# Moving a shared expert, deepening a tile loop and separating attention buffers in a two-layer kernel

**Trace summary.** How to read it: one execution, slowest core, us unless ns; L and a number is a source line. 1 busy time by engine, 2 the same in 40 slices (tenths; PEclk the granted TensorE clock), 3 DMA queues, 4 the chain that set the end, 5 groups by cost and what they waited for, 6 DMA issues and landing times. The chain is left out here.

```text
span 3216.1 us, 55934 instructions
## 1 busy us (share of the span) xinstructions
PE 2382.7 (74%) x19162; PEld 1274.4 (40%) x19163; DVE 1498.8 (47%) x3138; ACT 1270.0 (39%) x2404; POOL 331.8 (10%) x348
## 2 busy tenths in 40 slices
PE   2788822664768887879554768787887599999996
PEld 1444501443334444445332522222222555666653
DVE  2766630222377877778732236565654321111124
ACT  0233201221336766667562335464655412333320
POOL 0000034002211001110000210000000070000025
PEclk9889966998879988889786879999999599999998
DMA  8200012222564445644435552122220033111114
GB/s 226 75 0 0 0 46 90 86 85 72 170 139 118 91 91 124 140 96 100 99 69 174 155 138 57 53 63 53 63 56 12 10 119 122 46 44 44 46 57 135
DMA packets 301719, 270.39 MB, mean 84 GB/s; under 512 B 143696, under 2 KB 273888, under 8 KB 299488
## 3 DMA queue, kind: packets, MB, share of 16 engines
q1 hardware_dynamic: 288864, 233.25, 27.3%
q0 software_dynamic: 12672, 34.62, 3.8%
HBM read 145.44 MB, written 122.19 MB: 83 GB/s over the span
## 5 line engine op out<-in xcount | busy, mean ns | idle before, releaser
L2477 DVE TENSOR_REDUCE R<-PS 128x1 f32<-128x512 f32 x512 | 322.5, 684 | 167.6 <-PE PS L1383 161.2
L1877 ACT ACTIVATE R<-PS 128x512 f32<-128x512 f32 x512 | 276.4, 592 | 206.4 <-PE PS L1397 204.8
L1535 PE MATMUL PS<-EXP,R 128*128 x576 | 272.6, 596 | 0.0
L1383 PE MATMUL PS<-EXP 96*128 96x512 bf16 x512 | 192.6, 419 | 85.5 <-DVE R L2477 57.4
L2625 DVE TENSOR_TENSOR R<-R,PS 128x512 f32<-128x512 f32 x72 | 49.5, 687 | 369.2 <-PE PS L1535 369.2
L1700 ACT ACTIVATE EXP<-PS 32x512 f32<-32x512 f32 x256 | 150.5, 588 | 133.5 <-PE PS L1231 131.2
L1691 ACT ACTIVATE EXP<-PS 32x512 f32<-32x512 f32 x256 | 150.3, 587 | 95.0 <-PE PS L1210 92.7
L1397 PE MATMUL PS<-EXP 97*128 97x512 bf16 x512 | 159.8, 399 | 24.2 <-DMA EXP<-R 22.6
L1055 PE MATMUL PS<-EXP,WA 128*128 128x512 f32 x320 | 143.8, 598 | 3.9 <-DVE EXP L2208 3.9
L1383 PEld LDWEIGHTS PS<-EXP 96*128 96x128 bf16 x512 | 46.1, 99 | 253.9 <-DVE R L2477 188.2
L1406 PE MATMUL PS<-R,EXP 128*32 128x512 f32 x1024 | 143.2, 632 | 2.8 <-ACT R L1877 2.7
(11 more groups left out here) (333 smaller groups left out, 4184.0 us busy)
## 6 DMA issues: line engine op xcount, KB each, us to landing
EXP<-stack SPq DMA_DIRECT2D x384, 64.0 KB, 2.2
R<-xs SPq DMA_DIRECT2D x152, 128.0 KB, 2.0
ys<-R SPq DMA_DIRECT2D x152, 128.0 KB, 1.7
stack<-EXP SPq DMA_DIRECT2D x64, 192.0 KB, 2.7
xs<-WA SPq DMA_DIRECT2D x5, 2048.0 KB, 16.1
xs<-WA SPq DMA_DIRECT2D x4, 2304.0 KB, 17.3
qkv<-EXP SPq DMA_DIRECT2D x32, 256.0 KB, 4.2
R<-qkv SPq DMA_DIRECT2D x16, 512.0 KB, 8.6
```

The lines of the kernel that those rows point to most:

```text
L1383: nc.tensor.matmul(PS[:, s % 2, :], lhsT=q[0:SROWS, 0, hh, qt * P:qt * P + P], rhs=q[0:SROWS, 1, hh, :], start=True, stop=True).then_inc(m ...
L1535: last = nc.tensor.matmul(PS[:, bank, :], lhsT=XST[u][:, h, :], rhs=w[:, bass.ds(e, 1), h, :].rearrange("p e n -> p (e n)"), start=h == 0, ...
L1877: act.activation(PT[kt % 2][:, hh, :], PS[:, 3 + hh, :], ACT.Exp, scale=DH ** -0.5)\
L2477: dve.tensor_reduce(MXS[n % 2][:, s:s + 1], PS[:, s % 2, :], AX.X, ALU.max)\
```

**Timings so far.**

| stretch (us of the span) | stage | TensorE busy | VectorE busy | ScalarE busy | GpSimd busy | granted clock |
|---|---|---|---|---|---|---|
| 200 to 250 | first layer, steady blocks | 40.19 | 35.39 | 17.42 | 0.00 | 0.90 |
| 412 to 440 | routing | 7.94 | 19.49 | 3.58 | 0.88 | 0.68 |
| 450 to 500 | scatter | 0.00 | 0.00 | 0.00 | 38.12 | 0.50 |
| 600 to 650 | first layer's expert tiles | 34.79 | 11.50 | 11.55 | 0.00 | 1.00 |
| 1750 to 1800 | attention's preparation | 40.87 | 18.86 | 18.12 | 13.79 | 0.90 |
| 1950 to 2000 | attention | 41.91 | 30.32 | 27.32 | 0.00 | 0.90 |
| 2400 to 2450 | attention's last pair (DMA 17 GB/s) | 40.58 | 30.42 | 27.90 | 0.00 | 0.93 |

**Task.**

```python
# layer 0: x is (8, 512, 256): 4096 tokens of 256 values
x = x + L0_attn(layernorm(x))            # projections, a scan over time, a norm, Wo
xf = layernorm(x).reshape(-1, 256)
...
scores = softmax(xf @ Wg.T, axis=-1)     # 16 experts
wk, idx = top_k(scores, 2)
cw = sum(one_hot(idx, 16) * wk[..., None], axis=1)
h = gated(einsum('td,edh->teh', xf, W1)) # y -> u * silu(g), 128 hidden values
z = einsum('te,teh,ehd->td', cw, h, W2)
ys = gated(xf @ Ws1) @ Ws2               # shared expert, 256 hidden values
x = x + z + ys
# layer 1: a gated delta rule, then softmax attention of 16 heads of 16 values
# over 512 positions (8 sequences), then 8 experts of 512 hidden values, top 2,
# and a shared expert of 512 hidden values
```

**Change tried.**

1. In the first layer's three-stage loop the shared expert runs only in the two drain blocks (`sh = b and not a1`). The other six blocks (LATER) are done after the loop from HN0: the first one's hidden product ahead of the matmuls for the ranks, the rest after `pos_ready`, when GpSimd scatters.
2. The first layer's tile loop runs the down product of tile k-2, the turn of rows k+2, the turn of hidden k-1 and the gate and up of tile k+1 in one step; both expert numbers are read at the start of the step. SyncE's loads are issued six tiles ahead of the stores in program order.
3. QK, VA and the attention's other buffers in WORK move to the lower half of EXP. SyncE issues the first three groups' loads ahead of the last pair's stores, GpSimd writes QK's rows of ones before the preparation, and the early expert weights are loaded during the attention's last pair, with eg and ed changing places.

```diff
+        LATER = NBLK - 2
...
-        eg_w = EXP[:, 0:8192].rearrange("p (e k n) -> p e k n", e=E1, k=KC)
+        ed_w = EXP[:, 0:8192].rearrange("p (e k n) -> p e k n", e=E1, k=FT)
         eu_w = EXP[:, 8192:16384].rearrange("p (e k n) -> p e k n", e=E1, k=KC)
-        ed_w = EXP[:, 16384:24576].rearrange("p (e k n) -> p e k n", e=E1, k=FT)
+        eg_w = EXP[:, 16384:24576].rearrange("p (e k n) -> p e k n", e=E1, k=KC)
...
+        WORK = EXP[:, 0:12288]
         used[0] = 0
         QK = [work(2048).bitcast(BF16).rearrange("p (m h n) -> p m h n", m=2, h=4) for _ in range(4)]
         VA = [work(2048).rearrange("p (k h n) -> p k h n", k=KT, h=HEADS) for _ in range(2)]
...
             sp.wait_ge(scattered, 16 * 2 * NTOK)
-            rows0_in(0, 0, True)
-            rows0_in(0, 1, True)
-            rows0_in(0, 2)
-            with sp.Fori(0, NTILE0 // 2 - 2) as q:
+            for k in range(6):
+                rows0_in(0, k, k < 2)
+            with sp.Fori(0, NTILE0 // 2 - 3) as q:
                 for u in range(2):
-                    rows0_in(q, u + 3)
+                    rows0_in(q, u + 6)
                     rows0_out(q, u)
-            last = NTILE0 // 2 - 2
-            rows0_in(last, 3)
-            for k in range(4):
-                rows0_out(last, k)
+            for k in range(6):
+                rows0_out(NTILE0 // 2 - 3, k)
...
-            for e in range(E1):
-                load(eg_w[:, e, :, :], a["L1_ffn_e_gate"][e].rearrange("(k p) n -> p k n", p=P), exp_loaded)
-            for e in range(EARLY):
-                load(eu_w[:, e, :, :], a["L1_ffn_e_up"][e].rearrange("(k p) n -> p k n", p=P), exp_loaded)
-
-            with sp.Fori(0, NPAIR) as i:
+
+            def operands_store(i):
...
+            with sp.Fori(0, NPAIR - 1) as i:
+                operands_store(i)
...
+
+            def early_load(e):
+
+                if e < E1:
+                    load(eg_w[:, e, :, :], a["L1_ffn_e_gate"][e].rearrange("(k p) n -> p k n", p=P), exp_loaded)
+                else:
+                    load(eu_w[:, e - EARLY, :, :], a["L1_ffn_e_up"][e - EARLY].rearrange("(k p) n -> p k n", p=P),
+                         exp_loaded)
...
                         load_qk(i, n + 3)
                     elif not last:
                         load_qk(i + 1, n + 3 - NG)
+                    if last:
+                        for e in range((E1 + EARLY) * n // NG, (E1 + EARLY) * (n + 1) // NG):
+                            early_load(e)
+            sp.wait_ge(vo_stored.sem, vo_stored.at(1, 0))
             load_values(0, 0)
             for n in range(3):
                 load_qk(0, n)
+            operands_store(NPAIR - 1)
+            sp.wait_ge(vo_stored.sem, vo_stored.at(NPAIR, 0))
             with sp.Fori(0, NPAIR - 1) as i:
                 groups(i, False)
             groups(NPAIR - 1, True)
...
             pool.memset(VO, 1.0).then_inc(d_const, 1)
+            pool.wait_ge(d_const, 1)
+            for q in QK:
+                pool.memset(q[SROWS:SROWS + 1, 1, :, :], 1.0).then_inc(d_const, 1)
+            pool.wait_ge(d_const, 5)
...
-
-            pool.wait_ge(st_stored.sem, st_stored.at(NPAIR, 0))
-            for q in QK:
-                pool.memset(q[SROWS:SROWS + 1, 1, :, :], 1.0).then_inc(d_const, 1)
...
+            def shared_out(j, bank):
+                pe.wait_ge(h_ready.sem, h_ready.at(j, SH))
+                for i in range(NT):
+                    for r in range(SH):
+                        last = nc.tensor.matmul(PS[:, bank + i // 2, (i % 2) * C:(i % 2) * C + C],
+                                                lhsT=Hh[:, r, i * P:i * P + P], rhs=ws2[:, r, :],
+                                                start=r == 0, stop=r == SH - 1)
+                last.then_inc(z_ready.sem, 1)
+
             def first_layer(j, a1, a2, b, nxt):
                 j1, j2 = j - 1, j - 2
+                sh = b and not a1
+                k2 = j2 - LATER
...
                 if b:
-                    pe.wait_ge(z_added.sem, z_added.at(j2, 0))
+                    if sh:
+                        pe.wait_ge(z_added.sem, z_added.at(k2, 0))
                     turn(j2, normb_ready, xnb, 6, turnedb)
...
-                    shared_hidden(j2, 0)
+                if sh:
+                    pe.wait_ge(xTb_ready.sem, xTb_ready.at(j2, 2))
+                    shared_hidden(k2, 0)
                 if a1:
                     mix_project(j, 0, 2)
-                if b:
-                    pe.wait_ge(h_ready.sem, h_ready.at(j2, 1))
-                    shared_hidden(j2, 1)
+                if sh:
+                    pe.wait_ge(h_ready.sem, h_ready.at(k2, 1))
+                    shared_hidden(k2, 1)
...
-                if b:
-                    pe.wait_ge(h_ready.sem, h_ready.at(j2, SH))
+                if sh:
+                    shared_out(k2, 6)
+            stages(pe, first_layer)
...
-            stages(pe, first_layer)
+                        last = nc.tensor.transpose(PS[:, 2 + h, i * P:i * P + P], HN0[:, NT * j + i, h * P:h * P + P],
+                                                   ident[:, :])
+                last.then_inc(turnedb.sem, 1)
+
+            def shared_later(j):
+
+                pe.wait_ge(xTb_ready.sem, xTb_ready.at(NBLK + j, 2))
+                shared_hidden(NBLK - LATER + j, 0)
+                shared_hidden(NBLK - LATER + j, 1, 4)
+            pe.wait_ge(hn_kept.sem, hn_kept.at(NBLK, 0))
+            pe.wait_ge(z_added.sem, z_added.at(NBLK - LATER, 0))
+            turn_kept(0)
+            shared_later(0)
 
             pe.wait_ge(d_iota, 2)
             pe.wait_ge(masks_ready, 1)
@@ -1139,6 +1175,14 @@
                                         start=True, stop=True)
             last.then_inc(ranks_ready, 1)
             pe.wait_ge(pos_ready, 1)
+            for j in range(LATER):
+                if j:
+                    shared_later(j)
+                    pe.wait_ge(z_added.sem, z_added.at(NBLK - LATER + j, 0))
+                if j + 1 < LATER:
+                    turn_kept(j + 1)
+                shared_out(NBLK - LATER + j, 0)
+            pe.wait_ge(z_added.sem, z_added.at(NBLK, 0))
...
+            def down0(q, k, e):
+
+                pe.wait_ge(htt_ready.sem, htt_ready.at(q, k + 1))
+                pe.wait_ge(ys_ready.sem, ys_ready.at(q, k))
+                nc.tensor.matmul(PS[:, 7, 0:C], lhsT=HTT0[k % 2], rhs=w2[:, bass.ds(e, 1), :]
                                  .rearrange("p e n -> p (e n)"), start=True, stop=True).then_inc(y_out.sem, 1)
...
+            def between(q, k, old=True, older=True, rows=True, new=True):
+
+                e_down = expert0_of(q, k - 2) if older else None
+                e_next = expert0_of(q, k + 1) if new else None
+                if older:
+                    down0(q, k - 2, e_down)
+                if rows:
+                    turn_rows0(q, k + 2)
+                if old:
+                    turn_hidden0(q, k - 1)
+                if new:
+                    hidden0(q, k + 1, e_next)
+            e_first = expert0_of(0, 0)
             turn_rows0(0, 0)
-            tile0(0, 0, first=True)
-            tile0(0, 1)
+            turn_rows0(0, 1)
+            hidden0(0, 0, e_first)
+            between(0, 0, old=False, older=False)
+            between(0, 1, older=False)
             with pe.Fori(1, NTILE0 // 2 - 1) as q:
-                tile0(q, 0)
-                tile0(q, 1)
-            tile0(NTILE0 // 2 - 1, 0)
-            tile0(NTILE0 // 2 - 1, 1, final=True)
-            turn_hidden0(NTILE0 // 2, 0)
...
+            for j in range(LATER):
+                columns(NBLK + j, turnedb, 2, lambda h: XFB[:, h, :].rearrange("p (b t) -> p b t", b=B), xTb_ready)
+                shared_silu(NBLK - LATER + j, 0)
+                shared_silu(NBLK - LATER + j, 1, 5)
...
-                act.wait_ge(hk_ready.sem, hk_ready.at(q, u - 1))
-                act.activation(SGT0[u], PS[:, 2 + u, H0:2 * H0], ACT.Silu).then_inc(gsilu_ready.sem, 1)
-                if not first:
-                    hidden0_kept(q, u)
-                if not final:
-                    rows0_kept(q, u + 1)
+            def hidden0_kept(q, k):
+            def tile0(q, k, old=True, rows=True):
+                act.wait_ge(gate_ready.sem, gate_ready.at(q, k + 1))
+                act.wait_ge(hk_ready.sem, hk_ready.at(q, k - 1))
+                act.activation(SGT0[k], PS[:, 2 + k, H0:2 * H0], ACT.Silu).then_inc(gsilu_ready.sem, 1)
+                if rows:
+                    rows0_kept(q, k + 2)
+                if old:
+                    hidden0_kept(q, k - 1)
...
+            for n in range(SH):
+                shared_gated(NBLK - LATER, n, 6 - 2 * n)
             dve.wait_ge(ranks_ready, 1)
...
+            for j in range(LATER):
+                if j:
+                    for n in range(SH):
+                        shared_gated(NBLK - LATER + j, n, 6 - 2 * n)
+                dve.wait_ge(z_ready.sem, z_ready.at(NBLK - LATER + j, 1))
```

(127 more changed lines are left out.)

6 lines of the change are left out of this document (3 added, 3 removed).

**After the run.** The kernel now needs 3.6% less time.

The changed kernel takes 3113.14 us (3110.22 to 3116.86, 4 runs) for 3230.35 us before (3229.96 to 3236.95, 4 runs), a ratio of 0.9642 with a 95% interval of 0.9621 to 0.9663: 117 us less. The profiled executions lie only 103 us apart (spans of 3112.9 and 3216.1 us), because the one of before took 3217.8 us, 12 us less than its median; stages are compared in the profiles, totals in the timed runs.

What follows compares the result with a forecast made beforehand. The prediction took three stages as chains between engines, none bound by one engine throughout. It summed 57 - 8 + 20 + 19 - 9 + 9 = 88 us and forecast 3142 us, range 3105 to 3182 us.

Steps and rivals of the forecast that it cites:

- The blocks: First layer: VectorE waits about 9 us for the second projection; moving the shared expert saves 9.5 us in six blocks, 57 us.
- The scatter hides the moved work: Beside GpSimd's scatter: five and a half moved blocks at 12 to 13 us, some 70 us, fit into its 81 us.
- The routing: Before the scatter: the first moved hidden product stands before the rank matmuls that the scatter needs, minus 8 us.
- The tile loop: First layer's expert tiles: deeper order removes the 0.35 us wait, number reads may grow; 0.25 us from 80 tiles, 20 us.
- The attention's start: Before the first scores: TensorE idles 24.2 us; with separate buffers about 19 us of it go.
- Early loads ahead of the last stores: Preparation's last pair: 36 load issues, 16.86 us of SyncE, precede stores that ScalarE waits for, minus 9 us.
- Expert weights out of the preparation's start: Preparation's start: taking 6 MB of expert weights out shortens its stores' waits, plus 9 us.
- The weights in the attention's last pair: Attention's last pair: transfers are few there, so the moved expert weights fit.
- The strongest case for a slower kernel: Exposed number reads 48 us, half-clock blocks overrunning the scatter 45 us, stores held 17 us: about 3245 us; slower 0.03.

**Why the prediction held, and where it missed.**

The forecast was 3142 us with a range of 3105 to 3182 us; the kernel takes 3113 us, 117 us less than before where 88 us were summed up. The main cause of the measured time is the move of the shared expert: alone it took the kernel from 3224.6 to 3153.5 us. Of these 71 us, 52 (by the profiles) to 60 us come from the blocks and 6 us go back to the routing. Of the 17 to 25 us that are left, some 15 us are no work saved at all but the new place of VectorE's program, and the rest lies within what the delta rule varies by from run to run.

- **The blocks, said: 9.5 us from each of six blocks, 57 us, because VectorE waits for a projection that TensorE issues behind the shared expert.** Held: 52.2 us between the profiles, up to 60 us against other profiles of the same loop. In the changed kernel with only the 16 matmuls per block put back, their results not used, 39.2 us of it were gone again and the kernel took 3151.1 us; VectorE's wait for the projection went from 2.6 to 9.5 us a block. Replacing Silu by Copy in the kernel before, which removes ScalarE's table loads from the loop, gave nothing (ratio 1.0012).
- **The scatter hides the moved work, said: some 70 us of it fit into 81 us.** Held: a block took 12.0 us at full clock, TensorE was done at 466.5 us and the last issue came at 479.6 us, each issue as long as before. With five of the blocks held back until the scatter had landed, the kernel took 3169.7 us, 57 us more.
- **The routing, said: minus 8 us for the first block ahead of the rank matmuls.** 6.0 us: they began 8.2 us late, but ran in 1.88 us for 3.75 us, at a granted clock of 1.00 for 0.50, with TensorE at work for 8.85 us just before them and not idle.
- **The tile loop, said: 0.25 us a tile, 20 us.** The waits were read rightly, the size came out too small: 0.40 us, 31.4 us. The idle time changed as forecast in kind: ScalarE's wait of 0.35 us went and the "issue" time grew, from 0.58 to 0.81 us. What the sum lacked are 0.28 us by which TensorE's busy time itself shrank, because its matmuls run into each other more. The prediction put that busy time at 2.5 us a tile by adding up groups that overlap; by the windows it was 2.13 us before (34.79 of 50 us, at 3.06 us a tile) and 1.85 us after. With fixed expert numbers in place of those read from memory a step took 1.611 us for 2.646 us and the kernel 3031.7 us (one run), so the numbers, with the addresses that hang on them, cost 1.03 us a step and are what bounds the loop now.
- **The attention's start, said: plus 19 us from separate buffers.** 19.2 us: the gap between the preparation's last remainder on VectorE and the first score went from 20.4 to 1.2 us.
- **Early loads ahead of the last stores, said: minus 9 us.** 6.2 us, seen in the last pair alone: ScalarE waits 8.9 us for the store of the values, and 2.4 us less than before for the operand stores behind it.
- **Expert weights out of the preparation's start, said: plus 9 us.** This step failed. ScalarE's waits for the store queue came to 29.1 us before and 26.8 us after, in four waits each time; the first three are the same to 0.1 us without the weights (7.58, 7.22 and 7.20 us for 7.50, 7.20 and 7.19 us). The preparation came out 4.9 us longer, that is 6.2 us less about 1 us. The waits that were put down to the weights are the kernel's own: ScalarE may not write the split operands before SyncE has stored the last ones.
- **The weights in the attention's last pair, said: they fit.** Held as far as can be seen. TensorE's waits for loads in the last pair are 5.9 us, for 5.3 us before. The last pair takes 114.8 us for 113.4 us before. Over nine profiles it takes 109 to 115 us and follows the granted clock (0.98 to 0.93), not the weights: at 0.95 it takes 110 to 112 us with them and 112 us without.
- **What the sum did not have: 15 us from the place of the code.** Shifting VectorE's program by 18 needless instructions, in the kernel before, made it 14.8 us faster (ratio 0.9948, 0.9931 to 0.9964). Instruction transfers on the fetching queue fell from 28 to 18 in the attention, the idle time of 2.53 us ahead of the loop's first instruction went, and the attention took 552.1 us for 568.6 us. Two turns of the loop hold 8.4 of these 16.5 us; the others go with a granted clock of 0.95 for 0.93, which came with the shift for a reason that no run shows. The changed kernel has the 18 transfers too, at 0.94, and its attention is 10.4 us shorter than before. The Trainium skill, page "Runtime: NRT & Kernel Launch", section "Instruction fetch mechanics", says that a taken branch whose target is outside the engine's current instruction pages makes the sequencer fetch it first. By that rule a loop pays at its back edge by where its body lies; the trace agrees, with three transfers within the 7 us around that edge before, and none of the idle time after.

The terms with their measured sizes, 52 to 60 less 6, 31, 19 less 5, and 15, make 107 to 115 us, for the 117 us measured, or 109 to 112 us against the later medians of the kernel before. With the attention's own 10 us in place of the 15 us it is 102 to 110 us. That the forecast of 88 us came as near as it did owes something to luck: the 9 us of a step that failed stand against 15 us that no step had. What is left was not taken apart; the delta rule alone, whose code is the same everywhere, varied from 932 to 947 us between the profiles of nine kernels.

The strongest case for a slower kernel named three things. The first was that both reads of the expert number are exposed on TensorE: they are, but the idle time ahead of them grew by only 0.23 us a step, and the wait and the busy time saved outweigh it. The second was that the moved blocks run at half clock: beside the scatter they had a granted clock of 0.50 in their first 2.4 us, 0.91 in the next 13 us and 1.00 from then on. The third was that early loads hold the last stores back by 17 us: it was 6 us.

**What to carry to other kernels.**

Look in the trace for an engine that sits idle while GpSimd issues indirect transfers one by one: work that waits for nothing but kept inputs can be moved there whole, and costs only what stands ahead of the issue's own inputs. When a reordered pipeline is priced, count the overlap of back-to-back matmuls as well as the waits that vanish, and look for reads of registers that end up standing together. When a part of the program that was not edited changes its time, compare the instruction transfers, the "issue" idle time at the loops' back edges and the granted clock of that part, and then shift the code by needless instructions to see whether its place alone does it.

**What the runs showed of the hardware.**

- The place of a loop in an engine's program has a price: 18 instructions more ahead of the attention's loop on VectorE turned 28 instruction transfers in the attention into 18, 34.3 us into 30.1 us at each of two turns, and 3223.5 us into 3208.7 us. The attention's granted clock was 0.95 for 0.93.
- Two expert numbers read from memory on TensorE's sequencer, with the addresses that hang on them, cost 1.03 us a step; the trace shows 0.81 us as idle time.
- Table loads of 1283 ns on ScalarE, four to a block, cost nothing while another chain sets the pace (ratio 1.0012 without them).
- GpSimd's indirect issues, 962 ns each with 0.30 us between them, kept their pace with TensorE, ScalarE and VectorE at work beside them.
